# One literal order for the transfers on SyncE's queue, maxima rows split over two queues, an earlier fill of the value tile, and new instruction orders in a two-layer attention kernel

**Profiler page.** The page is one execution under the profiler, slowest core; times in us unless marked ns, Lnnn a source line. Parts: engine busy times, 40 slices in busy tenths (PEclk is TensorE's granted clock), DMA queues, the critical chain, the costliest instruction groups (busy, mean ns, idle before and its releaser), DMA issues.

```text
span 228.2 us, 4616 instructions
## 1 busy us (share of the span) xinstructions
PE 202.0 (89%) x1626; PEld 146.6 (64%) x1626; DVE 157.7 (69%) x392; ACT 130.2 (57%) x319; POOL 105.5 (46%) x153
## 2 busy tenths in 40 slices
...
GB/s 142 229 177 164 212 165 147 179 26 150 87 0 6 1 0 6 0 3 0 3 0 3 3 0 0 3 0 0 3 0 3 210 0 3 225 191 55 203 0 46
DMA packets 14666, 15.10 MB, mean 66 GB/s; under 512 B 1700, under 2 KB 12068, under 8 KB 14644
## 3 DMA queue, kind: packets, MB, share of 16 engines
...
## 4 chain that ended last, share of the span: by engine, by line
PE 54%; DVE 23%; DMA 7%; POOL 6%; issue 5%; SPq 1%; ACT 1%; POOLq 0%; ACTq 0%; DVEq 0%
PE PS L1235 6%; PE PS L1132 5%; DVE XH L718 5%; PE PS L1248 4%; PE PS L1074 3%; DVE MX L750 3%; PE PS L1221 3%; DMA POOLED<-MT 3%; PE PS L1069 3%; PE PS L1211 3%; PE PS L1089 3%; PE PS L1264 3%; PE PS L1094 2%; POOL ER L470 2%; PE PS L1200 2%
## 5 line engine op out<-in xcount | busy, mean ns | idle before, releaser
L750 DVE TENSOR_REDUCE MX<-PS 128x4 f32<-128x1024 f32 (+1 forms) x24 | 28.6, 1221 | 17.3 <-PE PS L1094 17.0
L449 POOL TENSOR_TENSOR POOLED<-POOLED,RC 128x512 f32<-128x512 f32 x32 | 32.8, 1046 | 13.2 <-DVE RC L857 13.2
L438 POOL TENSOR_SCALAR_AFFINE_SELECT PT<-PT 128x512 f32<-128x512 f32 x16 | 10.2, 637 | 57.8 <-ACT PT L573 57.8
L573 ACT ACTIVATE PT<-PS 128x768 f32<-128x768 f32 x32 | 24.9, 809 | 16.4 <-PE PS L1113 14.2
L646 ACT ACTIVATE POOLED<-PS,NM 128x256 f32<-128x256 f32 x64 | 29.5, 481 | 4.1 <-DVE NM L848 3.8
L718 DVE TENSOR_SCALAR XH<-X,MV,RS 128x128 f32<-128x128 f32 x32 | 18.5, 694 | 6.1 <-POOL RS L407 5.9
L848 DVE TENSOR_REDUCE NM<-PS 128x4 f32<-128x1024 f32 x16 | 19.4, 1216 | 4.3 <-PE PS L1235 4.3
L406 POOL TENSOR_SCALAR VE<-MV 128x2 f32<-128x2 f32 x20 | 5.8, 288 | 35.6 <-DVE MV L703 20.7
L677 ACT ACTIVATE POOLED<-PS,BI 128x256 f32<-128x256 f32 x32 | 12.5, 479 | 10.2 <-PE PS L1294 8.0
L1264 PE MATMUL PS<-POOLED,V 128*64 128x256 f32 x128 | 16.2, 387 | 1.4 <-DVE POOLED L864 1.4
L1235 PE MATMUL PS<-KT,VA 64*128 64x256 f32 x128 | 17.3, 396 | 0.0
...
## 6 DMA issues: line engine op xcount, KB each, us to landing
...
```

The lines of the kernel that those rows point to most:

```text
L449: g_.tensor_tensor(pr, pr, RC1[:, n % 2, 2 * h:2 * h + 2].unsqueeze(2).to_broadcast([P, 2, S]), ALU.mult).then_inc(s_p1p, 1)
L573: a.activation(PT0[:, n % 3, i:4:2, :], pair("T", n, i).rearrange("p (r n) -> p r n", r=2)[:, :, 0:384], ACT.Exp, scale=D0 ** -0.5).then_i ...
L750: v.tensor_reduce(MX0[:, b, it, :, hw * k:hw * (k + 1)], pair("S", n).rearrange("p (r h j) -> p r h j", r=2, h=hw), AXX, ALU.max, negate=T ...
```

**Old kernel.**

| | us |
|---|---|
| median of 3 runs | 230.12 |
| lowest and highest | 228.78, 234.61 |
| the profiled execution, its time | 229.93 |
| its span | 228.2 |
| TensorE busy in the span | 202.0 |
| VectorE, ScalarE, GpSimd busy | 157.7, 130.2, 105.5 |

**Computes.**

```python
x = x + tanh(g_xattn[0]) * L0_xattn(layernorm(x), ctx, ctx)   # 16 heads of 8, strictly causal
x = x + tanh(g_ffn[0])   * L0_ffn(layernorm(x))               # 6 token experts, top 1, exp / log
x = x + tanh(g_xattn[1]) * L1_xattn(layernorm(x), ctx)        # 8 heads of 64
x = x + tanh(g_ffn[1])   * L1_ffn(layernorm(x))               # 8 experts of 512, top 2 per batch
# L0_xattn: softmax(mask(q @ k.T / sqrt(8))) @ v @ W_o + b_o
# L1_ffn: the two experts are picked from the mean token of the batch; then gelu(x W1) W2, mix, norm
```

**Change tried.** All five tables are new, and seven edits go with them.

- SyncE: every transfer of its queue has a name in `SP_ORDER`. x, weights and context are reordered; `kv`'s two weight blocks come from SyncE at the start (no longer from ScalarE); the third slice of the context (for batches 2 and 3) comes behind `so:0:2`. `late` is split into `vec`, `wo:0`, `wo:1` and `w1:0`, and the last two come behind `shift:3`.
- Maxima rows: ScalarE issues only the DMA of the first half of QK; SyncE issues that of the second half with `shift:b`, which waits for `MT`. In the order, `shift:0` is ahead of `si:2` and `shift:1` ahead of `si:3`.
- `wgate` is ScalarE's third DMA of the start.
- GpSimd: `vaset` is ahead of `rstd:0:0`.
- TensorE: six `kv` products lie ahead of `S:0` (three before), `kv:3:0` and `kv:3:1` lie among the `S` of batches 0 and 1 (before: among layer 0's experts, at 89 and 99 us), `tok:2` lies behind `S:2`.
- VectorE: all `mid` and `lo` lie ahead of `mx:0` (before: `mid:3` behind `mx:7`, `lo:3` behind `mx:11`); the last norm's two `bn_stats` of a batch come together with one wait.
- The semaphore `d_late` becomes two, and `wo1` and `r1` wait for the second.

```diff
 PE_ORDER = table("""
-tok:0 xT:0:0 pk:0 pq:0 pk:1 xT:0:1 tok:1 pq:1 pk:2 xT:0:2 pq:2 pk:3 xT:0:3 tok:2 pq:3 kv:0:0 kv:0:1 kv:1:0 S:0
-S:1 S:2 kv:1:1 S:3 S:4 S:5 kv:2:0 S:6 S:7 mT:0 S:8 kv:2:1 S:9 T:0:0 S:10 T:0:1 S:11 T:1:0 T:1:1 T:2:0 S:12 T:2:1
-AV:0 mT:1 S:13 T:3:0 S:14 AV:1 T:3:1 S:15 hT:0 S:16 T:4:0 T:4:1 AV:2 AV:3 T:5:0 S:17 T:5:1 hT:1 AV:4 T:6:0 S:18
...
+tok:0 xT:0:0 pk:0 pq:0 tok:1 xT:0:1 pk:1 pq:1 kv:0:0 kv:0:1 kv:1:0 xT:0:2 kv:1:1 xT:0:3 pk:2 pk:3 pq:2 pq:3
+kv:2:0 kv:2:1 S:0 S:1 S:2 tok:2 S:3 S:4 S:5 kv:3:0 S:6 mT:0 S:7 S:8 kv:3:1 S:9 T:0:0 S:10 T:0:1 S:11 T:1:0 T:1:1
+T:2:0 AV:0 mT:1 T:2:1 S:12 S:13 AV:1 T:3:0 S:14 hT:0 T:3:1 S:15 AV:2 T:4:0 S:16 T:4:1 AV:3 S:17 T:5:0 T:5:1 hT:1
+AV:4 T:6:0 S:18 oT:0 T:6:1 S:19 wo0:0 T:7:0 AV:5 T:7:1 S:20 S:21 mT:2 S:22 AV:6 xT:1:0 AV:7 hT:2 S:23 hT:3 T:8:0
...
 DVE_ORDER = table("""
-st:0:0 ln:0:0 st:0:1 st:0:2 ln:0:1 sres:0 mid:0 lo:0 ln:0:2 st:0:3 sres:1 mid:1 ln:0:3 lo:1 sres:2 mid:2 lo:2
-sres:3 mx:0 mx:1 mx:2 mx:3 mx:4 mx:5 mparts:0 mx:6 mx:7 mid:3 mx:8 mx:9 mx:10 mx:11 lo:3 mparts:1 mx:12 mx:13
...
+st:0:0 ln:0:0 st:0:1 ln:0:1 sres:0 mid:0 lo:0 st:0:2 sres:1 st:0:3 mid:1 lo:1 ln:0:2 ln:0:3 sres:2 sres:3 mid:2
+lo:2 mid:3 lo:3 mx:0 mx:1 mx:2 mx:3 mx:4 mx:5 mparts:0 mx:6 mx:7 mx:8 mx:9 mx:10 mx:11 mparts:1 mx:12 mx:13
...
 POOL_ORDER = table("""
-rstd:0:0 vaset rstd:0:1 vecp rstd:0:2 rstd:0:3 mask:0 mask:1 mask:2 mask:3 mask:4 mask:5 bias:0:0 mask:6
...
+vaset rstd:0:0 rstd:0:1 rstd:0:2 rstd:0:3 mask:0 mask:1 mask:2 mask:3 mask:4 vecp bias:0:0 mask:5 bias:0:1
...
 SP_ORDER = table("""
-late:0 so:0:0 so:0:1 so:0:2 so:1:0 so:1:1 si:0 so:1:2 so:2:0 si:1 so:2:1 so:2:2 si:2 so:3:0 so:3:1 so:3:2 si:3
-late:1 w12:0 w12:1 w12:2 w12:3 outd:0 outd:1 outd:2 outd:3
+x:0 x:1 w0 c:0 c:1 w1:1 x:2 w1:2 one so:0:0 so:0:1 so:0:2 c:2 so:1:0 so:1:1 so:1:2 si:0 vec so:2:0 si:1 so:2:1
+so:2:2 so:3:0 wo:0 so:3:1 shift:0 si:2 so:3:2 shift:1 si:3 shift:2 shift:3 wo:1 w1:0 w12:0 w12:1 w12:2 w12:3
+outd:0 outd:1 outd:2 outd:3
 """)
...
+            def shift(b):
+
+                sp.wait_ge(s_mt, b + 1)
+                sp.dma_start(QK[64 + KR:64 + KS, 0, b, :].rearrange("k (h t) -> k h t", t=S),
+                             MT[16:32, b % 2, :]).then_inc(d_shift[b], 16)
...
             act.dma_start(AB[:, :], ab).then_inc(d_ab, 16)
+            act.dma_start(TG[:, 300:306], wgate).then_inc(d_wtd, 16)
             act.dma_start(VEC[:, 0:V_BO0], vecs[0:V_BO0].partition_broadcast(P)).then_inc(d_g, 16)
...
                 act.wait_ge(s_mt, b + 1)
-                for r in range(2):
-                    act.dma_start(QK[64 * r + KR:64 * r + KS, 0, b, :].rearrange("k (h t) -> k h t", t=S),
-                                  MT[16 * r:16 * r + 16, b % 2, :]).then_inc(d_shift[b], 16)
+                act.dma_start(QK[KR:KS, 0, b, :].rearrange("k (h t) -> k h t", t=S),
+                              MT[0:16, b % 2, :]).then_inc(d_shift[b], 16)
...
-                    link(v.bn_stats(ST[:, 2 * b + t, :], yt))
+                    last = v.bn_stats(ST[:, 2 * b + t, :], yt)
+                link(last)
+                for t in range(2):
                     last = v.bn_aggr(MV[:, 2 * b + t, :], ST[:, 2 * b + t, :])
-                    if t == 0:
-                        link(last)
```

More of the change, by code:

```diff
@@ L56 @@
 PE_ORDER = table("""
-tok:0 xT:0:0 pk:0 pq:0 pk:1 xT:0:1 tok:1 pq:1 pk:2 xT:0:2 pq:2 pk:3 xT:0:3 tok:2 pq:3 kv:0:0 kv:0:1 kv:1:0 S:0
-S:1 S:2 kv:1:1 S:3 S:4 S:5 kv:2:0 S:6 S:7 mT:0 S:8 kv:2:1 S:9 T:0:0 S:10 T:0:1 S:11 T:1:0 T:1:1 T:2:0 S:12 T:2:1
-AV:0 mT:1 S:13 T:3:0 S:14 AV:1 T:3:1 S:15 hT:0 S:16 T:4:0 T:4:1 AV:2 AV:3 T:5:0 S:17 T:5:1 hT:1 AV:4 T:6:0 S:18
-oT:0 S:19 mT:2 S:20 T:6:1 T:7:0 wo0:0 AV:5 S:21 T:7:1 T:8:0 AV:6 hT:2 T:8:1 T:9:0 S:22 xT:1:0 AV:7 gate:0 T:9:1
-T:10:0 lg:0 lg:1 hT:3 AV:8 T:10:1 S:23 oT:1 AV:9 T:11:0 pte:0 wo0:1 pte:1 val:0 mT:3 val:1 T:11:1 xT:1:1 kv:3:0
@@ L62 @@
-gate:1 lg:2 T:12:0 T:12:1 AV:10 AV:11 hT:4 T:13:0 T:13:1 lg:3 hT:5 AV:12 oT:2 kv:3:1 xT:2:0 T:14:0 wo0:2 q:0
-AV:13 T:14:1 T:15:0 sc:0 xT:1:2 pte:2 pte:3 gate:2 val:2 val:3 T:15:1 sc:1 sc:2 hT:6 lg:4 AV:14 AV:15 lg:5 tp:0
-hT:7 sc:3 oT:3 pte:4 pte:5 wo0:3 val:4 val:5 av1:0 xT:1:3 tp:1 gate:3 lg:6 lg:7 xT:2:1 av1:1 tp:2 q:1 tp:3 pte:6
-sc:4 sc:5 val:6 xT:2:2 av1:2 av1:3 sc:6 wo1:0 tp:4 sc:7 pte:7 q:2 val:7 tp:5 sc:8 tp:6 xT:3:0 sc:9 av1:4 av1:5
-tp:7 sc:10 r1:0 tp:8 sc:11 av1:6 av1:7 xT:2:3 tp:9 q:3 av1:8 tp:10 sc:12 sc:13 tp:11 wo1:1 sc:14 av1:9 tp:12
```

104 lines of the change are left out of this document (54 added, 50 removed).

**Estimate beforehand.** TensorE, busy 202.0 of 228.2 us, was taken as the bound, with holes and a low clock behind them. Gains of 13.42 less 2.2 give 11.2 us: span 217.0, median 218.9, said as 219.0, range 214.0 to 226.0.

**Effect.** New time over old: 0.959, so faster.

| | before | after |
|---|---|---|
| median of the runs | 231.36 us (4 runs) | 220.18 us (4 runs) |
| lowest and highest | 228.78, 234.61 | 218.92, 220.85 |
| profiled execution: time, span | 229.93, 228.2 | 218.92, 217.2 |
| TensorE busy, idle in the span | 202.0, 26.2 | 197.8, 19.4 |

The ratio after to before is 0.959, 95% interval 0.949 to 0.969: faster by some 4%. A ratio uses only the executions within 1.5% of a kernel's fastest, and as the kernel before scatters from 226.4 to 236.2 us, its part in the ratio lay near 228 us in the first set of experiments and near 231 in the other two. Its median over all runs was 232.3, 231.6 and 231.2 us in the three sets. I give both, and across sets I compare the kernels' own medians.

A forecast was written before the change was run, and what follows sets the result against it.

The forecast's parts named there:

- The start: Start of the kernel: `vaset` ahead of the norm gains 1.07 us, early `wgate` 2.53, the clock behind its hole 1.69.
- Gain 2.53, and with the hole its after-effect: At `tok:1`: early `wgate` removes the 2.53 us hole and the 1.69 us lost to the low clock behind it.
- the far side of these holes is TensorE's own work: Assumption under the sum: TensorE's own work sets the pace until 200 us, so gains at 20 or 60 us stay.
- The maxima rows: At `T:0:0` and `T:4:0`: copies issued ahead of `si:2` and `si:3` remove TensorE's waits of 2.32 and 2.96 us.
- The issue itself ... Cost 0: ScalarE's and SyncE's queues: ScalarE issues one copy, SyncE waits on `MT` with `si:2` and `si:3` queued behind; cost 0.
- `lo:3` early: Near 48.80 us: TensorE's wait for exponentials held by `lo:3` goes, gain 1.10 us (bounds 0 and 1.10).
- The clock from 44.7 to 64.3: TensorE from 44.7 to 64.3 us: of 3.31 us lost to a lowered clock, half, 1.65, comes back.
- `kv:3` and the moves behind: From 89 to 101 us: `kv:3:0` and `kv:3:1` leave as cover; with all other order moves TensorE idles 2.2 us more.
- Cover gone: Rival, chance 0.17: between 64 and 110 us the early gain is waited out, up to 6.9 us given back; 223.7.
- The maxima rows still queue: Rival, chance 0.10: ScalarE's copy is still held by `si:2` and `si:3`, both waits and half the clock's gain stay; 225.9.
- The literal order blocks itself: Rival, chance 0.04: `si:2` and `si:3`, held until `MT` of batches 0 and 1, delay `S:12`; slower, about 236.
- The queue is the bound: Rival, chance 0.08: nearly full DMA engines until 44 us bring batch 0's or 2's read back 4 us late; 227.

**Why the prediction was right, and what in it was not.**

The total came out: 220.18 against 219.0, well in the range, and the span of the profiled execution 217.2 against 217.0. The difference of the medians is 11.2 us, the sum said 11.2. In part that is luck: by the marks below the terms up to `T:0:0` were 0.5 us too large, those from there to `S:17` 0.7 too small, and the time given back behind 0.4 too small, and these cancel.

**The front, by two marks.** At `T:0:0` the kernel after is 3.66 us ahead in time (41.06 against 44.72) and has done two more `kv` products, 3.46 us: 7.12 us. The terms up to there are 1.07 + 2.53 + 1.69 + 2.32 = 7.61. At `S:17` it is ahead by 10.28 us (53.90 against 64.18) and 3.46, less 0.2 for a `T` that before had already done: 13.5. All the terms up to there are 13.32 (13.42 without the 0.10 of the last norm, which no run tried). `S:0` (28.63, said near 28) and `S:17` (said 54) came where the prediction had them, `T:0:0` 0.6 and `T:4:0` 1.5 us later (52.02, said 50.5).

**The start.** `xT:0:0` stood at 7.54 us, as said (7.6); batch 0's two norms took 0.60 us:

```profile
5.90 0.60 DVE L722 TENSOR_SCALAR XH<-X,MV,RS 128x128 f32<-128x128 f32 x2 [1.15 <-POOL RS L417]
...
7.54 0.69 PE L1021 MATMUL PS<-CST,XH 128*128 128x128 f32 x2
```

instead of the 2.84 of the earlier trace rows, with the fill out of the way. `tok:1` had no wait, and the clock was at 1.00 from 13.5 us. So each local reading was right. In the full change its 5.29 us can't be far off, as 7.12 of the 7.61 us up to `T:0:0` came. What failed is the step "Gain 2.53, and with the hole its after-effect" as a gain by itself: in the kernel before, the start's edits gave nothing to 2.8 us. Taken out of the kernel after they opened waits of 2.0 us, which cost 0.8 by the medians and 2.6 in the profiled pair. The prediction had said why this couldn't be: "the far side of these holes is TensorE's own work". For the start in the kernel before it isn't. Its far side is the pair of holes at 42 and 57 us, which are set by SyncE's queue and by `lo:3`.

**The maxima rows.** Right in place and size: `T:0:0` at 41.06 and `T:4:0` at 52.02 have no wait for a DMA, 2.32 and 2.96 us are gone. The Trainium skill's rule ("DMA: Bandwidth & Descriptors", section "Issuing engines are not separate DMA queues"), that a second issuer saves only issue time, is borne out: 219.79 us with one queue, 219.94 with two. (The prediction points there to the "third rival"; it is the second of its list.) The step "The issue itself ... Cost 0" was right in the kernel after and wrong where `mid:3` is late: with the rows alone, SyncE's in-order queue held its copy for 2.4 us (40.52 against 38.15).

**`lo:3` early, 1.10.** The term was probably too small: 1.9 us by the medians, within their noise, and up to 5.9 in the profiled pair. I had counted the one wait that the earlier trace rows shows and not that `mid:3` and `lo:3` also stand in front of `so:3:1` and `so:3:2` in SyncE's order, and with them in front of `shift:0`, `shift:1` and `si:3`.

**The clock from 44.7 to 64.3, 1.65 of 3.31.** Too small as well: every stretch is at 1.00. By the ledger, from `T:0:0` to `S:17` the kernel after gains 6.4 us (13.5 less 7.1), of which 3.7 are idle time (4.97 before, in the stretches from 44.72; 1.26 after), so the clock gave 2.7.

**`kv:3` and the moves behind, -2.2.** From `S:17` to the end 13.5 - 11.0 = 2.5 us are given back. The prediction had 2.1 (2.2 less the last norm's 0.1). The size is right in the sum, but one of the prediction's own signs of being wrong was met: "if TensorE is idle more than 5 us between 60 and 110". Before and after (us, busy us, instructions; TensorE first):

```profile
60.00:110.00 50.00, 48.08 (x505) 31.66 (x506) 34.45 (x91) 34.38 (x61) 23.27 (x38) 0.97 0.01 2
60.00:110.00 50.00, 44.59 (x473) 30.82 (x462) 38.67 (x106) 33.83 (x75) 25.91 (x40) 1.00 0.05 13
```

TensorE was idle 1.92 us there before and 5.41 after; from 60 to 100 us, where the prediction expected some 2 us more, it was 1.5 us more (1.72 and 3.23), and the waits of 0.81 and 1.38 us at 106 and 109 us come on top. As the same work comes some 10 us sooner after the change, the fair stretches are those from `S:17` on, 64.18 to 120 us before and 53.90 to 110 after: 1.48 us idle and 5.41, 3.9 more. That only 2.5 us reach the end is because TensorE idles 1.2 us less behind them (8.58 and 7.40), which the prediction had not counted. So the moves cost more where they were made than the 2.2 allowed.

Their cause was named only in part. VectorE's share was the reason given. The largest single wait, 1.20 us at 73.82, stands behind `prep:0`, which VectorE starts when it is through with the choice of the best expert, and that chain took longer (VectorE after):

```profile
69.20 0.17 DVE L800 TENSOR_REDUCE GM<-T 128x2 f32<-128x12 f32 x1
69.40 0.52 DVE L801 TENSOR_TENSOR T<-T,GM 128x12 f32<-128x12 f32 x1
69.96 0.55 DVE L804 TENSOR_TENSOR T<-T,CST 128x12 f32<-128x12 f32 x1
70.55 0.17 DVE L806 TENSOR_REDUCE GM<-T 128x2 f32<-128x12 f32 x1
70.75 0.58 DVE L807 TENSOR_TENSOR T<-T,GM 128x12 f32<-128x12 f32 x1
```

The same three products of 12 elements took 0.17 us each in the kernel before, at 77.91, 78.12 and 78.52 us. The difference of 1.14 us is nearly the wait. What stood beside them is told in the last section. That this is the cause of the 1.20 was read from the trace, not tried.

**The rivals.** "Cover gone" (223.7) was not seen in its size, 2.5 us against its 6.9, though the 3.9 us of idle time above are of its kind; with the later orders of before the time was the same. "The maxima rows still queue" was the right price for the wrong place: with both copies on ScalarE, beside the read, 226.58 (it said 225.9). "The literal order blocks itself" does exist in small, as the 2.4 us of `so:3:1`, and it was `mid:3`, not `MT`, that set it. Of "The queue is the bound" nothing was seen in the kernel after: no score waited for a read back.

**In all.** The sum was right because in the full change every one of the waits is lifted. As a list of what each edit is worth it was not: the start, 5.29 in the sum, gave 0 to 2.8 us alone and 1.8 beside the rows (223.84 to 222.03); the early rests gave probably more than their 1.10. By the traces, what the start's edits win depends on whether the two holes behind them are gone; by the medians this is not shown. How far rows and start fall short of adding up can't be said closer than this: the medians of before differ by 1.1 us from set to set, and the ratios' intervals are about 2% wide.
